# The first x1 tile's statistics moved ahead of the last tile's normalisation in the GLU stage

### What is the reference?

```python
x = x + _layernorm(_L0_attn_ref(_layernorm(x)))     # x1, this stage
x = x + _layernorm(_L0_ffn_ref(_layernorm(x)))      # x2 = _layernorm(x1) feeds the gate
...
# end of _L0_attn_ref
z = jnp.einsum('oh,bhl->bol', glu_W, y) + glu_b[None, :, None]
a, g = jnp.split(z, 2, axis=1)
y = a * jax.nn.sigmoid(g)
out = y @ out_W.T + out_b
return out + x
...
# start of _L0_ffn_ref
h = jax.nn.relu(jnp.einsum('bsh,oh->bso', x, gate_w1) + gate_b1)
```

### What does the change do?

In each pass of the block loop VectorE's program takes the first tile's `variance_x1` out of its place behind the last `normalise_r`, and puts it behind the last `residual`, ahead of `normalise_x`, `variance_x`, `low_g` and that `normalise_r`. On GpSimd the root of the first x1 tile goes ahead of the last `make_x1`. The instructions themselves are the same in kind and number.

```diff
--- before.py
+++ after.py
@@ -1440,6 +1440,8 @@
                             if i:
                                 normalise_r(before + i - 1)
                             residual(before + i)
+                            if i == TB - 1:
+                                variance_x1(before)
                         normalise_x(before + i + 1)
                         variance_x(before + i + 2)
                         if is_block(b + 1):
@@ -1461,7 +1463,6 @@
                         dve.wait_ge(w_lo, GATE_SPLIT)
                     if is_block(b - 1):
                         normalise_r(before + TB - 1)
-                        variance_x1(before)
                     if is_block(b):
                         low_v(b, 0)
                     for i in range(1, 4):
@@ -1555,8 +1556,9 @@
                         if 0 <= before + i + 2 < CH:
                             root_of(OF_X, before + i + 2)
                     if is_block(b - 1):
+                        root_of(OF_X1, before)
                         make_x1(before + TB - 1)
-                        for i in range(4):
+                        for i in range(1, 4):
                             root_of(OF_X1, before + i)
                 for j in range(OWN_CH):
                     pool.wait_ge(own_var, j + 1)
```

### Where does the old version spend its time?

The page is one execution under the profiler, slowest core; times in us unless marked ns, Lnnn a source line. Parts: engine busy times, 40 slices in busy tenths (PEclk is TensorE's granted clock), DMA queues, the critical chain, the costliest instruction groups (busy, mean ns, idle before and its releaser), DMA issues. The chain is left out here.

```text
span 1831.0 us, 30949 instructions; the slowest of 8 cores (1813.2 to 1831.0 us)
## 1 busy us (share of the span) xinstructions
PE 1543.2 (84%) x11205; PEld 1189.5 (65%) x11205; DVE 1249.6 (68%) x3073; ACT 695.8 (38%) x1348; POOL 570.4 (31%) x838
## 2 busy tenths in 40 slices
PE   4998676377989898489999999999999996378797
PEld 3776555255666555367787777777777775266675
DVE  4787776848645440476666676667766766899995
ACT  5997665142323211433333333333333322122222
POOL 3545765100000000044443443444343443022313
PEclk9999887788999999789999999999999998698999
DMA  3223453546888899712355555545555540899991
GB/s 99 70 76 104 108 135 81 144 115 161 218 209 214 215 228 242 235 55 67 93 156 151 157 156 155 154 142 155 150 159 153 145 157 1 288 310 319 321 328 46
DMA packets 182680, 296.22 MB, mean 162 GB/s; under 512 B 18280, under 2 KB 95848, under 8 KB 180480
## 3 DMA queue, kind: packets, MB, share of 16 engines
q1 hardware_dynamic: 132464, 255.11, 49.1%
q10 hardware_dynamic: 48640, 33.75, 6.8%
q0 software_dynamic: 1424, 5.37, 1.2%
HBM read 258.14 MB, written 103.15 MB: 197 GB/s over the span
## 5 line engine op out<-in xcount | busy, mean ns | idle before, releaser
L1533 POOL TENSOR_TENSOR rstdc<-varc,minus_half 128x1 f32<-128x1 f32 x192 | 153.5, 799 | 774.1 <-DVE varc L1351 774.1
L69 PE MATMUL zp<-g_hi,gw_hi 128*128 128x512 f32 x512 | 205.8, 402 | 22.3 <-DVE gw_lo L1450 22.3
L69 PE MATMUL zp<-g_hi,gw_lo 128*128 128x512 f32 x512 | 201.4, 393 | 0.0
L69 PE MATMUL zp<-g_lo,gw_hi 128*128 128x512 f32 x512 | 200.5, 392 | 0.0
L1802 DVE SCALAR_TENSOR_TENSOR mixed<-expert,gate,mixed 128x1024 f32<-128x1024 f32 x112 | 167.1, 1492 | 9.3 <-DMA expert<-tw_d 1.7
L830 PE MATMUL yp<-taps,u 128*64 128x128 f32 x1024 | 141.4, 407 | 13.4 <-DMA taps<-kernel_d 12.8
L1293 ACT ACTIVATE hp<-hp,gate_bias 128x512 f32<-128x512 f32 x64 | 42.4, 662 | 252.0 <-PE hp L69 252.0
L963 DVE TENSOR_TENSOR scan_a<-scan_same,states 128x64 f32<-128x64 f32 x248 | 55.8, 225 | 110.5 <-ACT states L886 102.1
L69 PEld LDWEIGHTS zp<-g_hi,gw_hi 128*128 128x128 f32 x512 | 97.1, 190 | 41.4 <-DVE gw_lo L1450 22.5
L1269 ACT ACTIVATE work<-zp,half_bias 128x512 f32<-128x512 f32 x64 | 44.0, 688 | 195.2 <-PE zp L69 195.2
L1417 DVE SCALAR_TENSOR_TENSOR work<-work 128x512 f32<-128x512 f32 x64 | 44.2, 690 | 106.3 <-ACT work L1271 106.3
(11 more groups left out here) (272 smaller groups left out, 3944.6 us busy)
## 6 DMA issues: line engine op xcount, KB each, us to landing
expert<-tw_d SPq DMA_DIRECT2D x128, 512.0 KB, 8.3
tw_d<-in_TW1T SPq DMA_DIRECT2D x64, 512.0 KB, 11.1
tw_d<-in_TW2T SPq DMA_DIRECT2D x64, 512.0 KB, 12.2
pg_in<-powers_d SPq DMA_DIRECT2D x64, 256.0 KB, 4.7
taps<-kernel_d SPq DMA_DIRECT2D x32, 512.0 KB, 7.3
pg_out<-powers_d SPq DMA_DIRECT2D x128, 128.0 KB, 6.3
y_d<-y_s ACTq DMA_DIRECT2D x32, 512.0 KB, 9.1
y_t<-y_d SPq DMA_DIRECT2D x64, 256.0 KB, 11.9
```

Of the source, the lines that this page charges most:

```text
L69: done = nc.tensor.matmul(out_, a, b, start=(first and k == 0 and m == 0), stop=(last and k == pairs - 1 and m == 2))
L1533: nc.gpsimd.tensor_tensor(rstdc[:, which, i], varc[:, which, i], s.minus_half[:, :], ALU.pow).then_inc(root[which], 1)
```

### What were the times without the change?

| | before |
|---|---|
| median of 3 runs, us | 1885.58 (1830.55 to 1931.57) |
| the profiled execution's own time, us | 1832.81 |
| its span on the slowest core, us | 1831.0 |
| spans of all 8 cores, us | 1813.2 to 1831.0 |
| mean granted TensorE clock, slowest core | 0.929 |
| PE / DVE / ACT / POOL busy, share of the span | 84% / 68% / 38% / 31% |
| busy in 1100 to 1200 us: PE, DVE, ACT, POOL, us | 97.58, 71.48, 36.48, 41.97 |
| granted clock in 1100 to 1200 us | 1.00 |

### Faster or slower?

Run time stayed within half a per cent, up by 0.46%.

The changed kernel is slower. Its median is 1837.08 us over 7 runs (1834.01 to 1840.08), that of the kernel before 1830.55 us over 7 runs, and the ratio is 1.0046 with a 95% interval of 1.0029 to 1.0063, about 8 us. The 1885.58 us quoted ahead of the prediction was the median of three runs of which two were disturbed; every ratio here leaves disturbed runs out, so it is not always the quotient of the two medians.

The account below looks back on a forecast made before the run. TensorE was taken to bound the GLU stage. Saving 13 x 0.96 = 12.5 us plus about 1 us for the first block, 13.5 us was taken off 1885.58 us, giving 1872 us, range 1812 to 1900 us.

Parts of the forecast that it names:

- The bound: GLU stage: TensorE sets the pace; its only wait of weight, each block's first transposition, loses about 0.96 us a block.
- VectorE's own order: VectorE, each block: of the moved 1.92 us, 1.00 falls into low_g's idle time; normalisation starts at 1290.44, not 1291.44.
- the normalisation "done near 1290.98": VectorE, first x1 tile: normalisation starts at 1290.44, done near 1290.98, just ahead of 1291.07 when TensorE could take it.
- the root "near 1290.4, with hardly any margin": GpSimd, first x1 tile: the 1.00 us root, behind the bias sum and root of x, ends near 1290.4.
- a lower clock without the gaps: TensorE: clock lower by 3% over some 700 us costs 21 us against 13 saved, 1893 us; no separate chance given.

### Why was the prediction wrong?

The prediction took 13.5 us off; the kernel became about 8 us slower (ratio 1.0046, 1.0029 to 1.0063). Its 1872 us were counted from 1885.58 us, while the median of seven runs of the same kernel is 1830.55 us; this part of the distance to the measured 1837.08 us has nothing to do with the change.

**The bound: right.** It named the wait of TensorE at each block's first transposition as what the stage loses: in 13 steady blocks the transposition stood 0.96 us later than TensorE could have taken it. With the wait fully removed (the first x1 tile's root early on GpSimd, and the last tile's sum held back until that tile is normalised) a block takes 46.07 in place of 47.07 us and the kernel 0.9911 of its time before. The time that the prediction wanted to save was there, but this change does not save it.

**VectorE's own order: right.** The prediction let the moved 1.92 us fall by 1.00 into an idle stretch, so that VectorE would be ready for the normalisation 1.00 us sooner. It was. Take the last residual's statistics as the origin, its final row. In the kernel before it starts at 1285.10, and the normalisation of the first x1 tile at 1291.44, 6.34 us later. After the change it starts at 1284.45, and the low part of v, the last instruction ahead of the normalisation, at 1289.14. The next instruction could follow that one 0.60 us later, as it did before (1290.84 to 1291.44), so at 1289.74 or 5.29 us from the origin, 1.05 us sooner. TensorE's last matmul ahead of the transposition starts 5.74 us from the same origin in both kernels (1285.10 to 1290.84, 1284.45 to 1290.19), so a step on this scale is a step of TensorE's wait.

**The main step that failed: the normalisation "done near 1290.98".** The prediction gave the normalisation of the first x1 tile 0.54 us from its start, its duration before, without asking what GpSimd would be doing then. The main cause of the measured slowdown is that this duration did not hold: GpSimd's sum of the last tile now runs beside that normalisation and holds it up. The change lets GpSimd begin its 1.26 us sum the moment the root is out, and the root is what releases the normalisation too, so the two now start 0.14 us apart. The normalisation took 1.41 us, 0.87 more, and ended 0.29 us after the sum. With the sum held back until the first x1 tile is normalised, and nothing else altered, it took 0.55 us, TensorE's wait fell from 1.24 to 0.38 us, and the ratio from 1.0046 to 0.9969. The Trainium skill, page "SBUF — State Buffer", section "Who interferes with whom", says that a VectorE `tensor_scalar` in its two-port mode and a GpSimd instruction compete for one pair of ports and that the later one blocks until the first is done. By that rule the normalisation ends only behind the sum, and the trace agrees: its end stood 0.29 us behind the sum's end whether it began 0.14 us after the sum (in the changed kernel) or 0.45 us after it (with the first x1 tile's root moved early). No run shows in which mode the normalisation ran.

**The second step that failed: the root "near 1290.4, with hardly any margin".** The margin was named, and the size was wrong. The prediction had the root of x at its old 0.55 us and the root of the first x1 tile at 1.00 us behind it; they took 1.09 us each, 2.06 us from the start of one to the end of the other, and VectorE idled 0.52 us. The root of x had run at 0.55 us with VectorE idle beside it, in the very 1.00 us that the change fills; now the low part of g, an instruction with two tiles as inputs, runs beside it. With the first x1 tile's root moved ahead of GpSimd's bias sum VectorE's 0.52 us of idle time vanished, but the normalisation still met the sum and took 1.50 us, and the kernel only broke even (0.9994, 0.9975 to 1.0013).

The terms close. From the same origin the normalisation was to start after 5.34 us and started after 5.90 us (1284.45 to 1290.35), 0.56 us late, and it lasted 0.87 us longer than forecast: 0.56 + 0.87 - 1.00 = 0.43 us, the growth of the wait (0.81 to 1.24 us). Thirteen blocks make 5.6 us and the first adds 1.0 us, 6.6 us in all; the interval of the ratio spans 5 to 12 us.

**The rival named: a lower clock without the gaps.** It did not come about. The granted clock was 1.00 from 900 to 1400 us before and after, and also in the kernel with the wait of the steady blocks fully removed, where TensorE was busy 100.00 us of the 100 from 1000 to 1100 us. The rival to weigh was another: which GpSimd instruction would now run beside the VectorE instruction that TensorE waits for.

### What carries over to other kernels?

When an instruction moves, its duration moves with it only if its neighbour on the other engine does. List what GpSimd runs beside each VectorE instruction of the critical path, before and after, and look in the trace for the longest case of the same kind of instruction (here 0.54 us as a rule, 0.88 us six times and 1.42 us once near the end of the stage): the price of the collision was there to be read. Idle time that a change fills may have been what kept another engine fast. And when one event releases both a critical instruction and an uncritical one that gets in its way, let the uncritical one wait for the critical one's result. A single such wait took the kernel from 1.0046 to 0.9969 of its time before.

### What did the runs show of the hardware?

A normalisation of 128x512 f32 on VectorE (`TENSOR_SCALAR`, one tile in, one tile out) takes 0.54 us alone and up to 1.51 us beside a GpSimd sum of two such tiles. It is not slowed in proportion: wherever it began 0.07 to 0.70 us into such a sum, it ended 0.28 to 0.30 us behind the sum's end, in 69 places of this stage in the traces of all six kernels. Statistics beside the same sum (`BATCH_NORM_STATS2`) keep their 0.68 to 0.70 us.

It also goes the other way. GpSimd's sum took 1.66 in place of 1.29 us when it began 0.16 us after VectorE's subtraction of two tiles, and a root of a single 128x1 column, 0.54 us next to an idle VectorE, took 0.98 to 1.09 us beside VectorE instructions with two tiles as inputs. A root that began 0.15 us after a normalisation took 0.80 us (1285.34 against 1285.19 in the kernel before). The Trainium skill, page "SBUF — State Buffer", section "Who interferes with whom", says that a VectorE instruction with two inputs in SBUF contends with a GpSimd instruction that reads SBUF; the rows with two-input instructions agree. How far each root is held up by which VectorE instruction was not tested by itself.
